# Spreading the keys on GpSimd, and a second expert and the normalisation on ScalarE, in a mixed-weight attention

### Which function is being tuned?

```python
weights = zeros_like(logits).at[arange(B)[:, None], idx].set(softmax(top2))   # (B, 4)
def moe_proj(W, b):
    Wc = einsum('be,ecd->bcd', weights, W)
    return einsum('btc,bcd->btd', x, Wc) + (weights @ b)[:, None, :]
q, k, v = (moe_proj(W, b).reshape(B, T, 16, 8) for W, b in ((Wq, bq), (Wk, bk), (Wv, bv)))
attn = softmax(einsum('bthd,bshd->bhts', q, k) / sqrt(8))
out = einsum('bhts,bshd->bthd', attn, v).reshape(B, T, C) @ Wo + bo
x = layernorm(x + out)
```

### What does the change do?

GpSimd now spreads the keys in this stage as in the other ones. ScalarE first copies the keys out of PSUM with their bias. ScalarE weights two experts instead of one, and GpSimd's first multiplication covers two instead of three. GpSimd computes the shift -mean * rstd for one column, and ScalarE normalises with it.

```diff
@@ mix(b), GpSimd
-                    shares = gate[:, 4 * b + 1:4 * b + 4].rearrange("p (e a) -> p e a", a=1).broadcast_to([C, 3, 3 * C])
-                    nc.gpsimd.tensor_tensor(w[:, 1:4, :], experts[:, 1:4, :], shares, ALU.mult).then_inc(mix_step, 1)
-                    pool.wait_ge(mix_first, b + 1)
+                    shares = gate[:, 4 * b + 2:4 * b + 4].rearrange("p (e a) -> p e a", a=1).broadcast_to([C, 2, 3 * C])
+                    nc.gpsimd.tensor_tensor(w[:, 2:4, :], experts[:, 2:4, :], shares, ALU.mult).then_inc(mix_step, 1)
+                    pool.wait_ge(mix_first, 2 * b + 2)
@@ GpSimd
+                def shift_of_mean(b):
+                    pool.wait_ge(rstd_done, b + 1)
+                    nc.gpsimd.tensor_scalar(nmean[:, b % 4:b % 4 + 1], mv[:, b % 4, 0:1], -1.0, rstd[:, b % 4:b % 4 + 1],
+                                            ALU.mult, ALU.mult).then_inc(nmean_done, 1)
                 if mixed:
                     mix(0)
                     mix(1)
                     mix(2)
-                if spread_on_pool:
-                    spread_keys(0)
+                spread_keys(0)
                 for t in range(B + (5 if closing else 0)):
-                    if spread_on_pool and t + 1 < B:
+                    if t + 1 < B:
                         spread_keys(t + 1)
                     if closing and 0 <= t - 4 < B:
                         rsqrt(t - 4)
-                        normalise(t - 4)
+                        if norm_on_act:
+                            shift_of_mean(t - 4)
+                        else:
+                            normalise(t - 4)
                     if mixed and t + 3 < B:
                         mix(t + 3)
@@ score(b), TensorE
-                    pe.wait_ge(k_done if spread_on_pool else k_copied, b + 1)
+                    pe.wait_ge(k_done, b + 1)
@@ ScalarE
-                    nc.scalar.activation(weighted[:, b % 2, 0, :], mixed[2][:, 0, :], ACT.Identity, scale=mixed[0][:, 4 * b:4 * b + 1]).then_inc(mix_first, 1)
+                    for e in range(2):
+                        nc.scalar.activation(weighted[:, b % 2, e, :], mixed[2][:, e, :], ACT.Identity,
+                                             scale=mixed[0][:, 4 * b + e:4 * b + e + 1]).then_inc(mix_first, 1)
                 def copy_qk(b):
                     act.wait_ge(projected, b + 1)
-                    ...
+                    if b >= 2:
+                        act.wait_ge(k_done, b - 1)
+                    k_bias = bk[:, :] if biased else (mixed[1][:, 1, b:b + 1] if mixed else 0.0)
+                    nc.scalar.activation(kT[:, b % 2, :], core.psum[:, MISC_BANK, K_AT], ACT.Identity, bias=k_bias).then_inc(k_copied, 1)
+                def normalise_here(b):
+                    act.wait_ge(nmean_done, b + 1)
+                    nc.scalar.activation(core.x[:, b, :], z[:, b % 4, :], ACT.Identity, bias=nmean[:, b % 4:b % 4 + 1],
+                                         scale=rstd[:, b % 4:b % 4 + 1]).then_inc(x_done, 1)
                 ...
                         copy_pT(t - 1, 1)
+                    if closing and norm_on_act and 0 <= t - 4 < B:
+                        normalise_here(t - 4)
@@ VectorE
-                def bias_and_spread_keys(b):
-                    ...
-                    nc.vector.scalar_tensor_tensor(out=keys_q[:, b % 2, :, :], in0=k_in, scalar=mixed[1][:, 1, b:b + 1], in1=mask,
-                                                   op0=ALU.add, op1=ALU.mult).then_inc(k_copied, 1)
-                if not spread_on_pool:
-                    bias_and_spread_keys(0)
                 for t in range(B + (5 if closing else 2)):
                     ...
-                    if not spread_on_pool and t + 1 < B:
-                        bias_and_spread_keys(t + 1)
```

More of the change, by code:

```diff
@@ L647, in build_attention8 @@
     HALF = H // 2
-    spread_on_pool = mixed is None
+    norm_on_act = mixed is not None
     closing = close_wo is not None or close_wo_load is not None
@@ L683, in build_attention8 @@
             ve = st.sb("ve", [T, 4])
+            nmean = st.sb("nmean", [T, 4])
+            nmean_done = st.sem("nmean_done")
             close_ready, o2_done, y_added, stat_done, mv_done, ve_done, rstd_done, x_done, xT_done, stored = (st.sem(n) for n in (
@@ L1030, in shift @@
                         nc.vector.tensor_tensor(sc[:, u % 4, :, :].rearrange("p (a j) n -> p a j n", a=2), scores(h), nm, ALU.add).then_inc(shifted, 1)
-                def bias_and_spread_keys(b):
-                    dve.wait_ge(projected, b + 1)
-                    k_in = core.psum[:, MISC_BANK, K_AT].rearrange("p (a n) -> p a n", a=1).broadcast_to([C, QUAD, nk])
-                    mask = place[:, :].rearrange("p (h a) -> p h a", a=1).broadcast_to([C, QUAD, nk])
-                    nc.vector.scalar_tensor_tensor(out=keys_q[:, b % 2, :, :], in0=k_in, scalar=mixed[1][:, 1, b:b + 1], in1=mask,
-                                                   op0=ALU.add, op1=ALU.mult).then_inc(k_copied, 1)
                 def outputs():
```

### What does the profiler show before the change?

How to read it: one execution, slowest core, us unless ns; L and a number is a source line. 1 busy time by engine, 2 the same in 40 slices (tenths; PEclk the granted TensorE clock), 3 DMA queues, 4 the chain that set the end, 5 groups by cost and what they waited for, 6 DMA issues and landing times. The chain is left out here.

```text
span 1387.0 us, 28035 instructions
## 1 busy us (share of the span) xinstructions
PE 1141.0 (82%) x10231; PEld 891.5 (64%) x10231; DVE 1022.1 (74%) x2520; ACT 870.9 (63%) x1625; POOL 541.9 (39%) x522
## 2 busy tenths in 40 slices
PE   6655989966668659999997999999999827888886
PEld 4233777755533536777766888888888725666664
DVE  3885777757495748999984677767767736999996
ACT  3543888863134547887873666666666605888885
POOL 0014777743103941333331000010000057799994
PEclk9965999996579979999998999999999957999998
DMA  4000000000200020000000000000000000000000
GB/s 103 0 0 6 1 2 2 2 7 1 46 0 1 1 54 1 2 2 2 2 2 26 1 1 1 1 2 1 1 1 1 1 6 1 9 9 9 9 17 17
DMA packets 23266, 12.23 MB, mean 9 GB/s; under 512 B 8822, under 2 KB 22818, under 8 KB 23138
## 3 DMA queue, kind: packets, MB, share of 16 engines
q1 hardware_dynamic: 23138, 10.49, 3.3%
HBM read 8.39 MB, written 2.10 MB: 8 GB/s over the span
## 5 line engine op out<-in xcount | busy, mean ns | idle before, releaser
L1632 POOL TENSOR_TENSOR xattn_rstd<-xattn_ve,pow_half 128x1 f32<-128x1 f32 x32 | 17.6, 549 | 343.4 <-DVE xattn_ve L1863 343.4
L1826 DVE TENSOR_REDUCE xattn_negmax<-psum 128x4 f32<-128x308 f32 x128 | 61.2, 478 | 98.4 <-PE psum L1699 98.4
L749 POOL TENSOR_SCALAR xattn_sc<-xattn_sc 128x616 f32<-128x616 f32 x64 | 111.6, 1744 | 46.1 <-DVE xattn_sc L1024 46.1
L1767 ACT ACTIVATE xattn_uv<-psum 128x616 f32<-128x616 f32 x124 | 84.7, 683 | 41.4 <-PE psum L1676 41.4
L1772 ACT ACTIVATE xattn_sc<-xattn_sc 128x308 f32<-128x308 f32 x128 | 58.9, 460 | 64.3 <-DVE xattn_sc L1833 60.7
L1011 DVE TENSOR_REDUCE attn_negmax<-psum 128x8 f32<-128x1024 f32 x64 | 77.8, 1216 | 17.6 <-PE psum L826 17.6
L1676 PE MATMUL psum<-ctxT,xattn_at 96*128 96x154 f32 x512 | 89.5, 297 | 1.5 <-DVE xattn_bt L1875 1.4
L1699 PE MATMUL psum<-xattn_uv,xT 128*128 128x308 f32 x256 | 87.6, 423 | 0.9 <-DVE xattn_uv L1878 0.9
L1676 PE MATMUL psum<-ctxT,xattn_bt 96*128 96x154 f32 x512 | 87.9, 294 | 0.0
L960 ACT ACTIVATE attn_pT<-psum 128x1024 f32<-128x1024 f32 x64 | 65.3, 1020 | 34.3 <-PE psum L844 34.3
L844 PE MATMUL psum<-ident,xattn_sc 128*77 128x128 f32 x512 | 71.3, 283 | 18.3 <-ACT xattn_sc L955 17.9
(11 more groups left out here) (321 smaller groups left out, 3385.3 us busy)
## 6 DMA issues: line engine op xcount, KB each, us to landing
setup_xin<-in_x_dram SPq DMA_DIRECT2D x8, 256.0 KB
out_dram<-x SPq DMA_DIRECT2D x8, 256.0 KB, 2.3
setup_cin<-in_ctx_dram SPq DMA_DIRECT2D x8, 115.5 KB
w_gate<-in_L_ffn_w_gate_dram SPq DMA_DIRECT2D x1, 512.0 KB, 4.4
w_up<-in_L_ffn_w_fc_dram SPq DMA_DIRECT2D x1, 512.0 KB, 7.1
w_down<-in_L_ffn_w_proj_dram SPq DMA_DIRECT2D x2, 256.0 KB, 6.8
xattn_wq<-in_L_xattn_Wq_dram SPq DMA_DIRECT2D x1, 512.0 KB, 4.8
xattn_wo<-in_L_xattn_Wo_dram SPq DMA_DIRECT2D x1, 512.0 KB, 9.2
```

The source lines that it names most:

```text
L749: nc.gpsimd.tensor_scalar(sc[:, u % 4, :, :], sc[:, u % 4, :, :], 0.0, None, ALU.min).then_inc(capped, 1)
L1767: nc.scalar.activation(uv[:, n % 2, :, :, 2 * nk * j:2 * nk * (j + 1)], core.psum[:, bank:bank + 2, 0:WIDE].rearrange("p u (b k) -> p u b ...
L1826: nc.vector.tensor_reduce(negmax[:, u % 2, :], scores(u), X_AXIS, ALU.max, negate=True).then_inc(max_step, 1)
```

### How fast was the old version?

| | |
|---|---|
| median of three runs | 1386.0 us |
| profiled execution, and its span | 1389.17 us, 1387.0 us |
| busy over the whole span | PE 82%, VectorE 74%, ScalarE 63%, GpSimd 39% |
| the changed stage | from about 1135 us to the end |
| GpSimd per batch there: root, normalise, three mix steps | 0.56, 0.80, 2.11, 1.82, 1.00 us |
| ScalarE's wait for the keys per batch there | 1.21 us |
| VectorE: one maximum, one shift | 1.22 us each |

### Faster or slower?

Change in run time: +1.4%.

The changed kernel takes 1406.4 us in the median (1405.3 to 1407.2) against 1385.8 us; the ratio is 1.0145 with a 95% interval of 1.0132 to 1.0158. It is 20.5 us slower.

The account below looks back on a forecast made before the run. It took a loop over two batches, through GpSimd and the way from spread to statistics, to bound the stage at 7.3 us a batch. Batches 12 us more, start about 5 more, last batches 1 or 2 back: 1402 us, range 1391 to 1416.

Parts of the forecast that it names:

- the batches: Changed stage: some 28 batches cost 0.45 us more each, 12 us in all.
- the start: Start of the stage: first spread stands behind three mixes instead of one, about 5 us more.
- the last batches: End of the stage: these batches, with no mix, give 1 or 2 us back.
- the two-batch loop: Spread to statistics 7.6 us, hand-over 0.1, GpSimd's root to spread 6.9: 7.3 us a batch.
- The shift of the mean: New work on GpSimd in each batch, estimated at 0.6 us with a gap.
- the gap behind the spread: GpSimd's new key spread: 1.04 us, put at 1.14 with a gap.
- The multiplication: GpSimd's first multiplication loses a third, 0.64 of 2.11 us.
- The second loop, over ScalarE: ScalarE's new normalisation waits for GpSimd as well, a loop of nearly the two-batch loop's length.
- the other side: GpSimd and ScalarE keep off the path, VectorE saves 0.66 us over 28 batches: 1373 us; faster by over 0.2%: 0.09.

### Why was the prediction right, and where its sum was wrong?

The main cause of the 20.5 us is the place of the normalisation in ScalarE's program. At the end of each turn of its loop over the batches ScalarE waits for the shift of the mean, which GpSimd computes from its reciprocal root, before it may begin the next turn, and so the last batches go in single file: the drain, from the last batch's first maximum to the end, takes 35.0 us instead of 22.3, which is 12.7 of the stage's 20.4 us. With the same instructions and that one instruction a batch later the drain is 22.4 us and the kernel takes 1396.2 us instead of 1406.4. With only the normalisation moved, and the keys and the mix as before, the drain is 35.1 us and the kernel takes 1404.5 us. The rest is a longer period of the 26 middle batches, 5.7 us, and a later start, 2.0 us.

- **The time and the direction: right, the time in part by luck.** Forecast 1402 us (1391 to 1416), measured 1406.4. But the parts were sized wrongly, and the errors offset one another: the batches were put at 12 us and cost 5.7, the start at 5 and cost 2.0, the last batches at a gain of 1 or 2 and cost 12.7. What the forecast called the main loss, the two-batch loop, is the smaller one.
- **The drain: the step that was wrong.** The prediction said that the last batches, with no mix, give 1 or 2 us back. They cost 12.7. It had seen that ScalarE's normalisation waits for GpSimd, and had counted this as a loop of the middle batches only. In the middle the loop's 7.06 us a batch stands beside a period of 6.88, so little is lost. In the drain the other work of a batch is gone, and a wait put into the order shows at its whole length: two of the last roots came 1.84 us apart before and come 3.97 us apart now. TensorE's clock added to it: the second step from root to root in the drain took 9.32 us at a mean granted clock of 0.63, against 4.23 before, and the like step with the normalisation moved alone, at the full clock, 7.03. The difference, 2.3 us, is an estimate of what the clock cost in that step. With the normalisation moved alone the low clock fell into the steps on either side (0.80 and 0.55), and the first three steps together took as long (23.0 against 22.9 us); what the clock costs in the whole drain was not measured apart. The low clock follows from the waits: with the same instructions and the wait moved, the clock stood at 1.00 in these three steps and they took 6.22, 4.23 and 3.92 us, as before the change.
- **The loop over two batches on GpSimd: right in form, 0.5 us too large in one term.** GpSimd's root stands ahead of the mix of the expert weights, the mix ahead of the spread of the keys, and the scores of those keys lead to the root after next. The prediction put spread to statistics at 7.6 us, the hand-over to the root at 0.1 and root to spread at 6.9, so 7.3 us a batch. Measured: 7.72 with the hand-over and 6.40, together 14.12, so 7.06. The shift of the mean had been estimated at 0.6 us with its gap and takes 0.22 from start to start; the gap behind the spread was counted twice, 0.1 us. The multiplication (0.64 less) and the spread (1.04) were exact. Hence the 26 batches cost 5.7 us and not 12.
- **The second loop, over ScalarE: right.** It was called nearly as long and is as long, 7.06 us. Neither can be blamed alone for the middle batches: with ScalarE's loop alone (only the normalisation moved) a batch takes 7.05 us, with GpSimd's alone (normalisation one batch later) 7.14, with both 7.10. Only with both cut, the normalisation later and the mix ahead of the root, did it fall to 6.52, and the kernel took 1379.8 us, 0.9963 (0.9950 to 0.9975) of before.
- **The start: right in kind, too large.** The first spread behind three mixes puts the first maximum 6.3 us later after the stage's start (19.5 against 13.2 us); the forecast was about 5. By the sixth batch 2.0 us are left, because the first batches, which have no statistics to wait for, run at 6.2 to 7.2 us where they took 6.9 to 7.8 before.
- **The gain on VectorE that the other side rested on** (0.66 us a batch, 1373 us) was real but stood behind the two loops: VectorE waited 15.6 us for scores in 23 middle batches after the change, 0.68 us in each.
- **Why the parts don't add up.** All but the normalisation costs about 18 us (1403.1 us with the normalisation back on GpSimd), the normalisation alone about 19 (1404.5), both together 20.5. Moving it to ScalarE takes 0.55 us off GpSimd's loop and brings the batches from 7.49 to 7.10 us, 10 us over the stage, and then loses 13 us in the drain. The second expert on ScalarE was in no run taken back by itself, so its own share stays open.

### What carries over to other kernels?

When work moves to another engine, ask in which order that engine meets its new wait, and go through the drain with it as well as the steady state: an in-order engine that waits for a result of its own turn closes a loop, and where the pipeline runs empty that loop can set the pace alone (here the drain took 35.0 us in place of 22.3). Give such an instruction a place one turn later, if its buffers allow it. If two loops have the same length, undoing either one alone leaves the pace (here 7.05 and 7.14 us a batch against 7.10); both have to be cut in one run (6.52).

### What did the runs show of the hardware that was not expected?

- A loop that leaves TensorE idle can cost twice. With the normalisation one batch later most pairs of batches take 14.05 us, but three long steps are 8.5 to 8.6 us instead of 7.6. The mean granted clock is 0.80 or 0.81 in all three. In the one shown here it had fallen after scores that waited 1.95 us for the spread; stretches of that run:

```profile
1257.00:1265.00 8.00, 6.05 (x77) 4.40 (x69) 6.42 (x12) 8.00 (x16) 7.04 (x9) 1.00 0.01 3
1265.00:1269.00 4.00, 4.00 (x46) 3.71 (x46) 3.80 (x4) 2.18 (x6) 3.78 (x3) 0.57 0.00 0
```

  There the three projections took 0.63 us each, and 0.39 at the full clock. The Trainium skill, page "TensorE: Matmul & The Clock Gate", section "What's actually happening", says that an idle TensorE goes to 1.2 GHz and a busy one to 2.4 GHz. The trace agrees with the two levels: after this gap the granted clock, 1.00 until then, was 0.57 in the mean of 1265 to 1269 us, with TensorE busy throughout, and 1.00 again from 1269 to 1276 us. But a wait of 1.92 us two batches earlier was followed by no fall, so what tips it is not shown here.
- GpSimd's multiplications with a broadcast operand are cheaper for each element than its additions of two full tiles: from 1467 ns at 768 columns (after) to 2107 at 1152 (before) is 1.67 ns a column, from 1010 at 384 to 1825 at 768 for the additions (both after) 2.12. No run separates the broadcast from the operation. The Trainium skill, page "GPSIMD Engine Reference", section 3.1, gives about 2.6 cycles per element for a tensor-tensor operation. By that figure and the page's 1.2 GHz an estimate is 2.17 ns; the additions agree, the multiplications are below it.
